# Masked attention with residual and layer norm: straight-line batches, the last attention of a phase moved, maxima ahead of scores

## The chip, the cores and the metric

The kernel runs on one core of one Trainium2 chip. The metric is device time in microseconds (us). TensorE (PE) does the matmuls, VectorE (DVE) the element-wise work on PSUM, ScalarE (ACT) exponentials and copies, GpSimd (POOL) sums over SBUF, and SyncE (SP) issues the transfers.

## The reference

Eight batches of 1024 nodes with 256 features, a boolean adjacency per batch, four heads of 64:

```python
q, k, v = split_heads(x @ Wq), split_heads(x @ Wk), split_heads(x @ Wv)
sim = einsum('bhid,bhjd->bhij', q, k) * 64 ** -0.5
sim = where(adj[:, None], sim, -finfo.max)
out = einsum('bhij,bhjd->bhid', softmax(sim, -1), v)
x = layernorm(x + merge_heads(out) @ Wo + bo)        # no scale or shift, eps 1e-5
```

All in float32. The adjacency has about 8 neighbours per row. x and adj are also handed in with rows and columns swapped.

## The kernel before

A batch is two phases of two heads each (`pp` 0 and 1; here: even and odd phase), so there are 16 phases. A phase walks over 8 key tiles `j` of 128. For each tile and each half `f` of the 1024 queries a *score* block `("s", (j, f))` is made with keys on the partitions: the two heads' matmuls go to two PSUM banks, each as three products of high and low parts (L314) and one product that subtracts the row maximum `mrow` (L318). VectorE adds the transposed mask (L455), ScalarE takes the exponential into `probs` (L635), GpSimd sums `probs` over the tiles (L811).

The maxima have to be there before a phase starts. They are made one phase ahead: `("max", (i, f))` multiplies only the high parts with queries on the partitions (L340), and VectorE adds the mask and reduces (L476). After tile 7, VectorE reduces to `m` (L484); `("mt", 0)` transposes `m` (L345), VectorE and ScalarE spread it into the two halves of `mrow` (L490, L650), and the score blocks of the next phase wait for that.

`("att", j)` multiplies `probs` of tile j with the values (L330); it stands one tile behind its scores, and attention 7 (`att_before`) in tile 0 of the next phase, followed on ScalarE by `raw`, which empties the attention's banks. The extra blocks of a tile are: `prj`, a projection of the next batch's queries or keys (L350), split by ScalarE into a high part (L656) and by VectorE into a low part (L499); `v`, the values (L358, copied by ScalarE, L662); `l`, the row sums of the phase before (L368); `o`, a part of the output (L378), which VectorE adds to the residual (L507) and prepares for the layer norm (L511); `agg`, the joined statistics (L516, then two small activations L675 and L677); `scale`, the normalised rows on ScalarE (L683); `conv`, masks from bytes on ScalarE (L624).

One list for each phase, `phase_order`, sets this order by hand, and TensorE, VectorE and ScalarE all walk through it in that order. PSUM has 6 banks in a ring (`BankRing`): a score or maxima block takes the next two, any other block the next one, and TensorE waits until the last user of the bank is done with it: for maxima that is VectorE's reduction, for scores the exponential, for a projection the low part, for `v` the copy. A block that is absent in the first or last batch still moves the ring on. As a tile has four blocks of two banks, the fourth of them always takes the banks of the first.

Batch 0 and batch 7 are written out, and batches 1 to 6 are three turns of a loop with two batches in a turn (`drive`). In the loop semaphores are waited for against registers, with an extra semaphore instruction behind some (`wait_apart`).

Of the kernel before, what the change touches and what calls it, by code (L numbers as in the profile page):

```python
# [56 lines left out]
class BankRing:  # L57


    def __init__(self, banks):  # L60
        self.banks, self.n, self.held = banks, 0, [None] * len(banks)

    def restart(self, b):

        self.n = 0
        self.held = [(kind, idx, b - 1, pp) for kind, idx, _, pp in self.held]

# [14 lines left out]
def masked_attention_residual_norm(nc, xt, x, adj, adjt, wq, wk, wv, wo, bo, out):  # L82
# [4 lines left out]
    T = N // P  # L87
# [12 lines left out]
    with ExitStack() as ctx:  # L100
# [6 lines left out]
        def sem(name):  # L107
# [44 lines left out]

        names = ("wq_in wk_in wv_in wo_in bias_in xt0_in xt1_in adj_in0 adj_in1 adj_in2 adj_in3 x_in out_st w_pool apart "
                 "ident_set const_set sel_set st_full pv_done max_full mt_full prj_full v_full l_full o_full "
# [61 lines left out]

        def drive(engine, body, ring=None):

            if ring is not None:
                ring.restart(0)  # L220
            body(0, 0, True, False)
            with engine.Fori(0, (B - 2) // 2) as turn:
                b = turn * 2 + 1
                if ring is not None:
                    ring.restart(b)
                body(b, 1, False, False)
                body(b + 1, 0, False, False)
            if ring is not None:
                ring.restart(B - 1)
            body(B - 1, 1, False, True)  # L230

        def wait_apart(engine, semaphore, value):
            engine.wait_ge(semaphore, value)
            if not isinstance(value, int):
                engine.sem_inc(S["apart"], 1)

# [3 lines left out]
        def _(sp):  # L240
            def load_adj(b, c, transposed):
                g = 4 * transposed + c
                if not (isinstance(b, int) and b == 0 and g < 4):
                    wait_apart(sp, S["conv"], b * 8 + (g - 3))
                src = (adjt_v if transposed else adj_v)[b, c]
                sp.dma_start(adj_u8[g % 4][:], src).then_inc(adj_in[g % 4], 16)

            def load_xt(b, f):

                if not (isinstance(b, int) and b == 0):  # L250
                    wait_apart(sp, S["prj_full"], n_prj(b * 2 - 1, 2 * f + 1))
                    wait_apart(sp, S["v_full"], n_four(b - 1, 2 * f + 1))
                fs = slice(f * HALF, (f + 1) * HALF)
                sp.dma_start(xt_sb[:, :, fs], xt_v[b][:, :, fs]).then_inc(xt_in[f], 16)

            def store(b):
                for f in range(2):
                    wait_apart(sp, S["y_done"], b * T + (T // 2) * (f + 1))
                    h = slice(f * T // 2, (f + 1) * T // 2)
                    sp.dma_start(out_v[b][:, h], y[:, h]).then_inc(S["out_st"], 16)  # L260

            def body(b, par, first, last):
                if not last:
                    load_xt(b + 1, 0)
                    for c in range(3):
                        load_adj(b + 1, c, False)
                    load_xt(b + 1, 1)
                    load_adj(b + 1, 3, False)
                    for c in range(4):
                        load_adj(b + 1, c, True)  # L270
                if not first:
                    store(b - 1)
                    wait_apart(sp, S["out_st"], b * 32)
                sp.dma_start(y[:], x_v[b]).then_inc(S["x_in"], 16)
# [10 lines left out]
            for c in range(4):  # L285
                load_adj(0, c, True)
            drive(nc.sync, body)
            store(B - 1)
# [3 lines left out]
        def _(pe):  # L292
# [27 lines left out]
            def attend(s, pp, j):  # L320
                if j == 0 and not (isinstance(s, int) and s == 0):
# [114 lines left out]
            pe.wait_ge(S["sel_set"], 6)  # L436
            drive(nc.tensor, body, ring)
            attend(2 * B - 1, 1, T - 1)
            ring.restart(B)
            for f in range(2):  # L440
# [8 lines left out]
        def _(dve):  # L449
# [17 lines left out]
            def maxima(s, b, i, f, banks):  # L467

                if f == 0:
                    if i % 2 == 0:  # L470
                        dve.wait_ge(S["conv"], n_conv(b, i // 2, False))
                    if i == 0 and not (isinstance(s, int) and s == 0):
                        dve.wait_ge(S["m_done"], s * 2)
                for h in range(2):
                    wait_apart(dve, S["max_full"], n_max(s, i, f, h))
                    nc.vector.tensor_tensor_reduce(  # L476
                        out=banks[h][:], in0=banks[h][:], in1=mask_n[:, i, f * HALF:(f + 1) * HALF], scale=1.0,
                        scalar=-3.0e38, op0=ALU.add, op1=ALU.max, accum_out=mx[:, i, h, f:f + 1]).then_inc(S["max_red"], 1)
                if i == T - 1 and f == 1:
                    dve.wait_ge(S["max_red"], n_max(s, i, 1, 1))  # L480
                    if not (isinstance(s, int) and s == 0):
# [31 lines left out]
            def aggregate(b, tiles):  # L513
                wait_apart(dve, S["y_stat"], b * T + tiles.stop)
                for t in range(T)[tiles]:
# [62 lines left out]
            for kind, idx, pp in PROLOGUE:  # L578
# [5 lines left out]
                elif kind == "max":  # L584
                    maxima(0, 0, *idx, banks)
            drive(nc.vector, body, ring)

            ring.restart(B)
            (bank, _), = ring.take("l", 0, B, 0)
# [22 lines left out]
        def _(act):  # L612
            ring = BankRing(all_banks)

            def convert(b, c, transposed):
                g = 4 * transposed + c
                act.wait_ge(adj_in[g % 4], b * 32 + 16 * (g // 4 + 1))
                if not (isinstance(b, int) and b == 0):
                    if transposed:
# [23 lines left out]
            def rows(s, bank):  # L643

                if isinstance(s, int) and s == 0:
                    act.wait_ge(S["sel_set"], 6)
# [11 lines left out]
            def values(b, c, bank):  # L658
                act.wait_ge(S["v_full"], n_four(b, c))
                if not (isinstance(b, int) and b == 0):  # L660
                    act.wait_ge(S["pv_done"], n_tile(b * 2 - 1, 2 * c + 1))
                nc.scalar.copy(v_sb[:, 2 * c:2 * c + 2, :], bank[:].rearrange("p (t d) -> p t d", t=2)).then_inc(S["v_ready"], 1)  # L662

            def row_sums(s, f, bank):
                act.wait_ge(S["l_full"], n_half(s, f))
                if f == 0 and not (isinstance(s, int) and s == 0):
                    act.wait_ge(S["n_done"], s)
# [60 lines left out]
            for kind, idx, pp in PROLOGUE:  # L728
# [6 lines left out]
                elif kind == "v":  # L735
                    values(0, idx, banks[0])
            drive(nc.scalar, body, ring)
            ring.restart(B)
            raw_step(2 * B - 1, 1, B, False)
# [12 lines left out]
        def _(pool):  # L752
# [27 lines left out]
            def deviation(b):  # L780

                def link(n):
                    wait_apart(pool, S["y_rstd"], b * 7 + n)

# [39 lines left out]

            drive(nc.gpsimd, body)
            normalise(2 * B - 1, 1, slice(HALF, N))
# [27 lines left out]
```

## Time and profile before

| | us |
|---|---|
| time of the kernel, median of 3 runs | 983.66 (981.65 to 985.69) |
| the profiled execution | 983.75 |
| its span, first to last instruction | 982.0 |
| mean granted TensorE clock, of full speed | 0.974 |
| busy: PE, DVE, ACT, POOL | 898.4, 779.5, 585.1, 670.5 |

An engine is busy while one of its instructions runs. PEld is TensorE's weight load, which overlaps with its matmuls. In a timeline row the bracket at the end is the idle time of that engine just before the row, and which instruction ended it; "issue" means that nothing in the profile explains it. Rows of several instructions give their number (x4) and the time over all of them; the two heads' matmuls of a pair overlap, and so do neighbouring rows by a few hundredths.

### The profile page before, as it was taken

The numbers are of one execution on the slowest core, as the hardware profiler recorded it, in microseconds if no ns is written. First come the engines' busy times: TensorE is split into PE (matmuls) and PEld (weight loads), VectorE is DVE, ScalarE is ACT, GpSimd is POOL, SyncE is SP. The second block draws the span as 40 slices with busy tenths as digits, with TensorE's granted clock in tenths as the row PEclk, the third lists the DMA queues.
The fourth block names the chain that finished last, engine by engine and source line by source line (L and its number), as shares of the span: only waits on it lengthen the run. The fifth ranks groups of instructions, "written<-read, shape, count | busy, mean of one in ns | idle before, by whom it ended". The sixth has DMA issues, their size and how long they took to land.

```text
span 982.0 us, 15840 instructions
## 1 busy us (share of the span) xinstructions
PE 898.4 (91%) x4504; PEld 454.5 (46%) x4504; DVE 779.5 (79%) x1840; ACT 585.1 (60%) x906; POOL 670.5 (68%) x237
## 2 busy tenths in 40 slices
PE   7898999999999997999999999699999999999874
PEld 2544444455444453444444454345454454455433
DVE  4988787888878875788787877578878788889686
ACT  3555757547665574746766476464767547663651
POOL 0057596937978398593988739688497956979523
PEclk9999999999999998999999999899999999999997
DMA  4210111000410003100040000400004000110021
GB/s 155 76 43 23 54 54 33 23 14 10 136 48 22 12 23 121 44 22 12 22 141 21 22 12 22 140 25 22 13 22 150 23 12 12 49 38 1 1 86 43
DMA packets 39853, 44.24 MB, mean 45 GB/s; under 512 B 1744, under 2 KB 35664, under 8 KB 39760
## 3 DMA queue, kind: packets, MB, share of 16 engines
q1 hardware_dynamic: 39760, 43.13, 13.8%
q8 instruction: 43, 0.70, 0.3%
q14 instruction: 50, 0.41, 0.1%
HBM read 34.73 MB, written 8.39 MB: 44 GB/s over the span
## 4 chain that ended last, share of the span: by engine, by line
PE 70%; DVE 15%; issue 8%; ACT 4%; DVEq 1%; DMA 1%; SPq 0%; ACTq 0%
PE ot_ps L330 23%; PE ps L350 12%; PE ps L314 11%; DVE ps L476 7%; PE ps L340 7%; PE ps L378 6%; PE ps L358 6%; PE ps L318 3%; ACT staged L656 3%; PE ps L368 3%; DVE ps L455 2%; DVE mx L476 1%; DVE y L507 1%; DVE psums L464 1%; DVE mrow L490 1%
## 5 line engine op out<-in xcount | busy, mean ns | idle before, releaser
L811 POOL TENSOR_TENSOR psums<-psums,probs 128x2048 f32<-128x2048 f32 x90 | 410.2, 4558 | 53.3 <-ACT probs L635 49.5
L635 ACT ACTIVATE probs<-ps 128x512 f32<-128x512 f32 x512 | 296.3, 597 | 171.6 <-DVE ps L455 169.9
L476 DVE CUSTOM_DVE_ANT_0 ps<-ps,mask_n 128x512 f32<-128x512 f32 x512 | 342.4, 713 | 60.1 <-PE ps L340 54.1
L455 DVE TENSOR_TENSOR ps<-ps,mask_t 128x512 f32<-128x512 f32 x512 | 322.8, 698 | 14.3 <-PE ps L318 13.9
L314 PE MATMUL ps<-staged 64*128 64x512 f32 x1536 | 238.1, 414 | 41.2 <-DVE mrow L490 30.8
L330 PE MATMUL ot_ps<-probs,v_sb 128*64 128x512 f32 x1024 | 250.1, 609 | 0.1
L811 POOL TENSOR_TENSOR psums<-probs 128x2048 f32<-128x2048 f32 x15 | 68.9, 4593 | 204.4 <-PE ps L368 153.4
L314 PEld LDWEIGHTS ps<-staged 64*128 64x128 f32 x1536 | 146.0, 191 | 99.0 <-issue 37.0
L340 PE MATMUL ps<-staged 64*128 64x512 f32 x512 | 125.1, 483 | 14.3 <-DVE mx L476 6.2
L499 DVE TENSOR_TENSOR staged<-ps,staged 128x512 fp32r<-128x512 f32 x64 | 44.3, 691 | 90.0 <-ACT staged L656 90.0
L330 PEld LDWEIGHTS ot_ps<-probs,v_sb 128*64 128x64 f32 x1024 | 62.6, 137 | 110.0 <-issue 107.0
L340 PEld LDWEIGHTS ps<-staged 64*128 64x128 f32 x512 | 49.9, 186 | 126.2 <-issue 69.8
L318 PE MATMUL ps<-mrow,sel 64*128 64x512 f32 x512 | 106.3, 404 | 0.0
L656 ACT CAST staged<-ps 128x512 fp32r<-128x512 f32 x64 | 37.5, 586 | 79.9 <-PE ps L350 79.9
L476 DVE DVE_READ_ACCUMULATOR2_ANT mx<- 128x1 f32 x512 | 72.8, 142 | 0.0
L350 PE MATMUL ps<-xt_sb,wq 128*128 128x512 f32 x128 | 65.1, 632 | 6.6 <-DMA xt_sb<-in_xt_dram 6.6
L624 ACT ACTIVATE mask_n<-adj_u 128x2048 bf16<-128x2048 uint8 x32 | 61.2, 1911 | 7.3 <-DMA adj_u<-in_adj_dram 7.3
L378 PE MATMUL ps<-wo,ot 128*128 128x256 f32 x256 | 61.8, 397 | 4.0 <-DVE ot L597 4.0
L350 PE MATMUL ps<-xt_sb,wk 128*128 128x512 f32 x128 | 64.3, 625 | 0.1
L358 PE MATMUL ps<-wv,xt_sb 128*128 128x256 f32 x256 | 63.8, 392 | 0.1
L624 ACT ACTIVATE mask_t<-adj_u 128x2048 bf16<-128x2048 uint8 x32 | 60.9, 1907 | 0.0
L358 PEld LDWEIGHTS ps<-wv,xt_sb 128*128 128x128 f32 x256 | 46.0, 189 | 29.9 <-ACT probs L635 22.5
(65 smaller groups left out, 622.1 us busy)
## 6 DMA issues: line engine op xcount, KB each, us to landing
xt_sb<-in_xt_dram SPq DMA_DIRECT2D x16, 512.0 KB, 4.1
adj_u<-in_adj_dram SPq DMA_DIRECT2D x32, 256.0 KB, 5.9
adj_u<-in_adjt_dram SPq DMA_DIRECT2D x32, 256.0 KB, 2.7
y<-in_x_dram SPq DMA_DIRECT2D x8, 1024.0 KB, 5.6
out_dram<-y SPq DMA_DIRECT2D x16, 512.0 KB, 3.0
wq<-in_wq_dram SPq DMA_DIRECT2D x1, 256.0 KB, 2.9
wk<-in_wk_dram SPq DMA_DIRECT2D x1, 256.0 KB, 5.3
wv<-in_wv_dram SPq DMA_DIRECT2D x1, 256.0 KB, 6.5
```

What stands on the lines that cost most here:

```text
L314: nc.tensor.matmul(banks[h][:], keys[own, js], queries[own, fs], start=keys is hi[r][1] and queries is hi[r][0], stop=False)
L318: nc.tensor.matmul(banks[h][:], sel[own], mrow[own, fs], start=False, stop=True).then_inc(S["st_full"], 1)
L330: last = nc.tensor.matmul(ot_ps[h * DH:(h + 1) * DH, f], v_sb[:, j, c:c + DH], probs[j % RING][:, h, fs], start=(j == 0), stop=(j == T - 1))
L340: nc.tensor.matmul(banks[h][:], hi[r][0][own, i * P:(i + 1) * P], hi[r][1][own, f * HALF:(f + 1) * HALF], start=True, stop=True).then_inc( ...
L350: last = nc.tensor.matmul(bank[:], w_sb[which][:, kt, pp * P:(pp + 1) * P], xt_sb[:, kt, f * HALF:(f + 1) * HALF], start=(kt == 0), stop=( ...
L358: last = nc.tensor.matmul(bank[:, t * D:(t + 1) * D], xt_sb[:, kt, j * P:(j + 1) * P], w_sb[2][:, kt, :], start=(kt == 0), stop=(kt == KT ...
L378: last = nc.tensor.matmul(bank[:, t * D:(t + 1) * D], ot[:, kt, i * P:(i + 1) * P], w_sb[3][:, kt, :], start=(kt == 0), stop=(kt == KT - 1))
L455: nc.vector.tensor_tensor(out=banks[h][:], in0=banks[h][:], in1=mask_t[:, j, f * HALF:(f + 1) * HALF], op=ALU.add).then_inc(S["masked"], 1)
L476: nc.vector.tensor_tensor_reduce(out=banks[h][:], in0=banks[h][:], in1=mask_n[:, i, f * HALF:(f + 1) * HALF], scale=1.0, scalar=-3.0e38, o ...
L624: nc.scalar.activation(dst, adj_u8[g % 4][:], ACT.Copy, bias=-BIG, scale=BIG).then_inc(S["conv"], 1)
L635: nc.scalar.activation(probs[j % RING][:, h, f * HALF:(f + 1) * HALF], banks[h][:], ACT.Exp, scale=SCALE).then_inc(S["p_ready"], 1)
L811: nc.gpsimd.tensor_tensor(out=psums[:], in0=(probs[0] if j == 1 else psums)[:], in1=probs[j % RING][:], op=ALU.add).then_inc(S["sum_done"], 1)
```

## The change

Three things. All eight batches are written out, so all waits are on constants and `BankRing.restart` and `wait_apart` go. In each tile both maxima blocks come ahead of both score blocks. Attention 7 and `raw` move to the end of their own phase, right behind attention 6 and ahead of `mt`, and `v` 3 or `o` 3 (`begin`) comes behind `mt`. With it the other extras move to other tiles, attention waits for each half of `probs` by itself, GpSimd normalises after its first sum instead of its second, SP loads the first half of the transposed x one batch ahead, and the exponentials of tiles 4 to 7 repeat their ring wait for the second half.

```diff
@@ phase_order
+    begin = {0: [("v", 3)], 1: [("o", 3)]}[pp]
     extra = {
-        0: {0: [("v", 3)], 2: [("prj", 0)], 3: [("prj", 1)], 4: [("prj", 2)], 5: [("prj", 3)],
-            6: [("o", 0), ("o", 1)], 7: [("o", 2), ("o", 3)]},
-        1: {0: [("prj", 0)], 1: [("agg", 0)], 2: [("v", 0)], 3: [("prj", 1), ("scale", 0)], 4: [("v", 1), ("scale", 2)],
-            5: [("prj", 2), ("scale", 4)], 6: [("v", 2), ("scale", 6)], 7: [("prj", 3)]},
+        0: {0: [("prj", 0)], 2: [("prj", 1)], 3: [("prj", 2)], 4: [("prj", 3)], 5: [("o", 0)], 6: [("o", 1), ("o", 2)]},
+        1: {0: [("agg", 0), ("prj", 0)], 2: [("v", 0)], 3: [("prj", 1), ("scale", 0)], 4: [("v", 1), ("scale", 2)],
+            5: [("prj", 2), ("prj", 3), ("scale", 4)], 6: [("v", 2), ("scale", 6)]},
     }[pp]
-    order = [("mt", 0)]
+    order = [("att_before", 7), ("raw", 0), ("mt", 0)] + begin
     for j in range(8):
-        order += [("max", (j, 0)), ("s", (j, 0)), ("s", (j, 1)), ("max", (j, 1))]
-        order += [("att", j - 1)] if j else [("att_before", 7), ("raw", 0)]
+        order += [("max", (j, 0)), ("max", (j, 1)), ("s", (j, 0)), ("s", (j, 1))]
+        if j:
+            order.append(("att", j - 1))
...
@@ drive, now for every engine
-            body(0, 0, True, False)
-            with engine.Fori(0, (B - 2) // 2) as turn:
-                b = turn * 2 + 1
...
-                body(b, 1, False, False)
-                body(b + 1, 0, False, False)
...
-            body(B - 1, 1, False, True)
+            for b in range(B):
+                body(b, b % 2, b == 0, b == B - 1)
...
@@ SP, body
                 if not last:
-                    load_xt(b + 1, 0)
+                    if first:
+                        load_xt(b + 1, 0)
...
+                    if b + 2 < B:
+                        load_xt(b + 2, 0)
                 if not first:
                     store(b - 1)
...
@@ PE, attend
-                pe.wait_ge(S["p_ready"], n_unit(s, j, 1, 1))
                 for f in range(2):
+                    pe.wait_ge(S["p_ready"], n_unit(s, j, f, 1))
...
@@ ACT, exp
-                if f == 0 and not (isinstance(s, int) and s == 0 and j < RING):
+                if f == 0 and s > 0 or j >= RING:
...
@@ POOL, body
-                        if j == 2 and not (first and pp == 0):
+                        if j == 1 and not (first and pp == 0):
```

## Rows read from the trace of the kernel before

**Rows 1.** The page: its span, and its share line of PE.

```profile
span 982.0 us, 15840 instructions
...
PE 898.4 (91%) x4504; PEld 454.5 (46%) x4504; DVE 779.5 (79%) x1840; ACT 585.1 (60%) x906; POOL 670.5 (68%) x237
```

**Rows 2.** Groups of instructions by line: busy us, mean ns | idle before, releasers.

```profile
L314 PE MATMUL ps<-staged 64*128 64x512 f32 x1536 | 238.1, 414 | 41.2 <-DVE mrow L490 30.8 <-ACT probs L635 6.7 <-DVE mx L476 0.4
...
L340 PEld LDWEIGHTS ps<-staged 64*128 64x128 f32 x512 | 49.9, 186 | 126.2 <-issue 69.8 <-DVE mx L476 46.5 <-ACT probs L635 6.9
```

**Rows 3.** Phases: window, us, PE, PEld, DVE, ACT, POOL busy, PEclk, DMA share, GB/s.

```profile
147.53:207.11 59.58, 56.79 (x290) 28.82 (x290) 48.95 (x114) 35.16 (x52) 46.92 (x13) 1.00 0.09 28
...
207.11:263.72 56.61, 54.28 (x274) 26.66 (x273) 45.45 (x113) 38.48 (x62) 39.04 (x18) 0.97 0.08 26
...
381.58:448.01 66.43, 60.22 (x289) 30.46 (x289) 48.34 (x112) 34.57 (x51) 46.99 (x13) 0.92 0.18 56
...
448.01:503.23 55.22, 52.88 (x274) 25.94 (x273) 45.35 (x113) 38.48 (x62) 39.02 (x18) 1.00 0.08 27
...
620.68:686.43 65.75, 58.38 (x289) 30.00 (x289) 48.35 (x112) 34.46 (x51) 47.34 (x13) 0.95 0.18 58
```

**Rows 4.** Timeline of two tiles, TensorE: start us, us, instruction.

```profile
230.16 0.50 PE L340 MATMUL ps<-staged 64*128 64x512 f32 x2
...
232.37 0.45 PE L340 MATMUL ps<-staged 64*128 64x512 f32 x2
...
232.74 1.94 PE L330 MATMUL ot_ps<-probs,v_sb 128*64 128x512 f32 x8
...
234.61 1.98 PE L350 MATMUL ps<-xt_sb,wk 128*128 128x512 f32 x4
...
236.52 0.50 PE L340 MATMUL ps<-staged 64*128 64x512 f32 x2
...
239.31 0.51 PE L340 MATMUL ps<-staged 64*128 64x512 f32 x2
```

**Rows 5.** The same two tiles on VectorE and ScalarE.

```profile
230.85 0.70 DVE L476 CUSTOM_DVE_ANT_0 ps<-ps,mask_n 128x512 f32<-128x512 f32 x1 [1.27 <-PE ps L340]
...
236.63 0.59 ACT L656 CAST staged<-ps 128x512 fp32r<-128x512 f32 x1 [1.36 <-PE ps L350]
...
237.86 0.69 DVE L476 CUSTOM_DVE_ANT_0 ps<-ps,mask_n 128x512 f32<-128x512 f32 x1
...
239.11 2.52 DVE L455 TENSOR_TENSOR ps<-ps,mask_t 128x512 f32<-128x512 f32 x4
...
239.88 2.39 ACT L635 ACTIVATE probs<-ps 128x512 f32<-128x512 f32 x4 [1.67 <-DVE ps L455]
```

**Rows 6.** Timeline of TensorE in a tile behind two output blocks.

```profile
198.11 0.50 PE L340 MATMUL ps<-staged 64*128 64x512 f32 x2
...
201.06 0.50 PE L340 MATMUL ps<-staged 64*128 64x512 f32 x2 [0.58 <-DVE mx L476]
```

**Rows 7.** Timeline of TensorE: a held score group, and the next.

```profile
54.15 0.96 PE L314 MATMUL ps<-staged 64*128 64x512 f32 x6 [0.18 <-DVE mx L476]
...
55.16 0.89 PE L314 MATMUL ps<-staged 64*128 64x512 f32 x6
```

**Rows 8.** Timeline of a phase border.

```profile
263.52 0.27 PE L345 MATMUL ps<-ident,m 128*80 128x128 f32 x1
...
265.66 1.12 ACT L650 ACTIVATE mrow<-ps,place 80x128 fp32r<-80x128 f32 x4 [1.35 <-DVE mrow L490]
...
265.77 0.96 PE L314 MATMUL ps<-staged 64*128 64x512 f32 x6 [1.55 <-DVE mrow L490]
```

**Rows 9.** Timeline of VectorE: the statistics joined.

```profile
223.27 0.64 DVE L516 BATCH_NORM_AGGREGATE mv<-stats 128x2 f32<-128x6 f32 x8
```

**Rows 10.** Timeline of VectorE at a turn of the loop.

```profile
385.69 0.69 DVE L490 TENSOR_TENSOR mrow<-ps,place 80x512 fp32r<-80x512 f32 x1 [4.89 <-issue]
```

**Rows 11.** Timeline of TensorE: the border inside batch 0.

```profile
94.66 0.97 PE L314 MATMUL ps<-staged 64*128 64x512 f32 x6 [0.44 <-DVE mrow L490]
```

More of the change, by code:

```diff
@@ L61, in __init__ @@
         self.banks, self.n, self.held = banks, 0, [None] * len(banks)
-    def restart(self, b):
-        self.n = 0
-        self.held = [(kind, idx, b - 1, pp) for kind, idx, _, pp in self.held]
     def skip(self, kind):
@@ L215, in present, with drive @@
             return True
-        def drive(engine, body, ring=None):
-            if ring is not None:
-                ring.restart(0)
-            body(0, 0, True, False)
-            with engine.Fori(0, (B - 2) // 2) as turn:
-                b = turn * 2 + 1
-                if ring is not None:
-                    ring.restart(b)
-                body(b, 1, False, False)
-                body(b + 1, 0, False, False)
-            if ring is not None:
-                ring.restart(B - 1)
-            body(B - 1, 1, False, True)
[L232 to L235, printed above, removed]
+        def drive(body):
+            for b in range(B):
+                body(b, b % 2, b == 0, b == B - 1)
         block = ctx.enter_context(nc.Block())
@@ L242, in load_adj @@
                 g = 4 * transposed + c
-                if not (isinstance(b, int) and b == 0 and g < 4):
-                    wait_apart(sp, S["conv"], b * 8 + (g - 3))
+                if b > 0 or g >= 4:
+                    sp.wait_ge(S["conv"], b * 8 + (g - 3))
                 src = (adjt_v if transposed else adj_v)[b, c]
@@ L248, in load_xt @@
             def load_xt(b, f):
-                if not (isinstance(b, int) and b == 0):
-                    wait_apart(sp, S["prj_full"], n_prj(b * 2 - 1, 2 * f + 1))
-                    wait_apart(sp, S["v_full"], n_four(b - 1, 2 * f + 1))
+                if b > 0:
+                    sp.wait_ge(S["prj_full"], n_prj(b * 2 - 1, 2 * f + 1))
+                    sp.wait_ge(S["v_full"], n_four(b - 1, 2 * f + 1))
                 fs = slice(f * HALF, (f + 1) * HALF)
@@ L257, in store @@
                 for f in range(2):
-                    wait_apart(sp, S["y_done"], b * T + (T // 2) * (f + 1))
+                    sp.wait_ge(S["y_done"], b * T + (T // 2) * (f + 1))
                     h = slice(f * T // 2, (f + 1) * T // 2)
@@ L286, in _ @@
                 load_adj(0, c, True)
-            drive(nc.sync, body)
+            drive(body)
             store(B - 1)
@@ L320, in attend @@
             def attend(s, pp, j):
-                if j == 0 and not (isinstance(s, int) and s == 0):
+                if j == 0 and s > 0:
                     pe.wait_ge(S["ot_raw"], n_half(s - 1, 1))
@@ L436, in _ @@
             pe.wait_ge(S["sel_set"], 6)
-            drive(nc.tensor, body, ring)
+            drive(body)
             attend(2 * B - 1, 1, T - 1)
-            ring.restart(B)
             for f in range(2):
@@ L471, in maxima @@
                         dve.wait_ge(S["conv"], n_conv(b, i // 2, False))
-                    if i == 0 and not (isinstance(s, int) and s == 0):
+                    if i == 0 and s > 0:
                         dve.wait_ge(S["m_done"], s * 2)
                 for h in range(2):
-                    wait_apart(dve, S["max_full"], n_max(s, i, f, h))
+                    dve.wait_ge(S["max_full"], n_max(s, i, f, h))
                     nc.vector.tensor_tensor_reduce(
@@ L480, in maxima @@
                     dve.wait_ge(S["max_red"], n_max(s, i, 1, 1))
-                    if not (isinstance(s, int) and s == 0):
+                    if s > 0:
                         dve.wait_ge(S["mt_full"], s)
@@ L513, in aggregate @@
             def aggregate(b, tiles):
-                wait_apart(dve, S["y_stat"], b * T + tiles.stop)
+                dve.wait_ge(S["y_stat"], b * T + tiles.stop)
                 for t in range(T)[tiles]:
@@ L585, in _ @@
                     maxima(0, 0, *idx, banks)
-            drive(nc.vector, body, ring)
-            ring.restart(B)
+            drive(body)
             (bank, _), = ring.take("l", 0, B, 0)
@@ L617, in convert @@
                 act.wait_ge(adj_in[g % 4], b * 32 + 16 * (g // 4 + 1))
-                if not (isinstance(b, int) and b == 0):
+                if b > 0:
                     if transposed:
@@ L643, in rows @@
             def rows(s, bank):
-                if isinstance(s, int) and s == 0:
+                if s == 0:
                     act.wait_ge(S["sel_set"], 6)
@@ L659, in values @@
                 act.wait_ge(S["v_full"], n_four(b, c))
-                if not (isinstance(b, int) and b == 0):
+                if b > 0:
                     act.wait_ge(S["pv_done"], n_tile(b * 2 - 1, 2 * c + 1))
@@ L665, in row_sums @@
                 act.wait_ge(S["l_full"], n_half(s, f))
-                if f == 0 and not (isinstance(s, int) and s == 0):
+                if f == 0 and s > 0:
                     act.wait_ge(S["n_done"], s)
@@ L736, in _ @@
                     values(0, idx, banks[0])
-            drive(nc.scalar, body, ring)
-            ring.restart(B)
+            drive(body)
             raw_step(2 * B - 1, 1, B, False)
@@ L782, in link @@
                 def link(n):
-                    wait_apart(pool, S["y_rstd"], b * 7 + n)
+                    pool.wait_ge(S["y_rstd"], b * 7 + n)
                 pool.wait_ge(S["near_done"], b * 2 + 2)
@@ L823, in body @@
                                                 op=ALU.add).then_inc(S["xb_done"], 1)
-            drive(nc.gpsimd, body)
+            drive(body)
             normalise(2 * B - 1, 1, slice(HALF, N))
```

4 lines of the change are left out of this document (2 added, 2 removed).

## The prediction

> **What bounds the kernel now.** I read the page first. TensorE (PE) is busy 91% of the span, VectorE (DVE) 79% [rows 1]: the program is TensorE's queue, and a change is worth what it does to the idle time in that queue. The groups by line say what that idle time is: the first score matmuls of a phase wait 30.8 us for `mrow`, and the weight loads of the maxima matmuls wait 46.5 us for VectorE's maxima [rows 2]. The second is the one to remember. Next, the stage table: an undisturbed even phase takes 59.6 us, an odd one 56.6 us (55.2 where the clock stays whole), and the two even phases behind a turn of the loop 66.4 and 65.8 us [rows 3].
>
> Then two tiles in the timeline. A tile is maxima group M0, scores S0, S1, maxima M1, attention of the tile before, extra block. I measure from M0 to the next M0. Six banks go round in pairs, so the fourth pair of a tile always gets M0's banks and must wait until VectorE has reduced M0. Behind a `v` block M0 starts at 230.16, VectorE takes it up at 230.85 (0.69 later), the fourth group starts at 232.37, attention 0.37 later and lasts 1.87, the extra block 1.91: 6.36 us in all [rows 4, 5]. Behind a projection ScalarE's high part and VectorE's low part come first, so VectorE takes M0 up 1.34 us after its start, and the fourth group starts 1.45 us after that (237.86 to 239.31) [rows 4, 5]; behind two output blocks M0 to fourth is 2.95 us, which less 1.45 makes 1.50 [rows 6]. So the path through a tile is: M0, VectorE's two reductions, fourth group, attention, extra. Today the fourth group is M1, the short one (about 0.4 us).
>
> **The change, part by part.**
>
> *1. Maxima ahead of scores.* The order becomes M0, M1, S0, S1, and the bank ring is untouched: the fourth group is now S1. Two things follow. Ahead of the fourth group TensorE has M0, M1, S0 to do, about 1.6 us (today 2.2, from 230.16 to 232.37), while VectorE gives M0's banks back after 0.69+1.45 = 2.14 us at the earliest. And S1 behind a wait takes 1.01 us to the next group (54.15 to 55.16) [rows 7] where M1 took 0.4. A tile behind `v` or row sums is 0.69+1.45+1.01+1.87 = 5.02 us plus its extra block (today 6.36-1.91 = 4.45); behind a projection 5.67 (today 5.06). Each tile loses 0.58 us on average. VectorE's total work is the same, and it has 1.27 us of slack ahead of M0 [rows 5], but that does not help: it cannot take up M0 before M0 exists. Tiles 1 to 7 of both phases of a batch: 14 x 0.58 = **+8.1 us**. Bounds: 0.51 each if the cold start of S1 costs nothing (2.14-1.63), 0.65 if the separate waits of attention for its two halves cost 0.07.
>
> By the Trainium skill (Perfetto Trace Analysis, Matmuls) independent matmul groups should rotate through PSUM banks so that the emptying of one overlaps the matmuls of the next. This trace agrees, with the 46.5 us above: the ring does rotate, but the new order leaves less TensorE work (1.6 us for 2.2) between a pair's filling and its reuse. The rule gives no number of its own here.
>
> *2. Where the extras go.* A tile whose M0 stands behind an output block has VectorE late by 1.50 instead of 0.69. Outputs move from two double blocks (tiles 6, 7) to tile 5 (one), tile 6 (two), and the start of the odd phase (one). Among tiles 1 to 7 there are as many behind a projection as before (seven), and one more behind an output: **+0.8**.
>
> *3. The phase border.* Today: transposition of the maxima at 263.52, M0, then a wait of 1.55 us for `mrow`, S0 at 265.77 [rows 8]. M0 of tile 1 comes about 8.6 us after the transposition in an even phase and 10.1 in an odd one, 1.4 of it the slow clock (56.61 against 55.22) [rows 3]. The change joins attention 7 to attention 6, ahead of the transposition, and puts `v` or `o` 3 behind it. These cover `mrow`: ScalarE had its half ready 3.26 us after the transposition [rows 8], and the new S1 of tile 0 comes no earlier than 0.2+1.9+2.14 = 4.2. So the `mrow` wait goes. In its place: attention 7 now waits for the exponentials of tile 7. VectorE's four masks of a tile take 2.52 us and ScalarE's last exponential ends 0.64 us after the last mask [rows 5]. In tile 7 the masks begin after both maxima and the reduction to `m`, at 0.69+2.51+0.4 = 3.6 us from M0; the last exponential ends at 6.7. Attention 6 ends at 5.0, so attention 7 ends near 7.7 instead of 6.9: 0.8 us of waiting, and 2.68 from the end of attention 6 to that of attention 7.
> Tile 0 has no attention any more, and is then short on TensorE (0.69+1.45+1.01+1.93 = 5.08 us with its projection, 5.89 behind an output), while VectorE needs 4.9 us from 0.69 on and ScalarE's queue holds four exponentials ahead of the projection's high part. The last ends at 6.3, high part 6.9, low part 7.5: VectorE takes up M0 of tile 1 2.46 us after its start instead of 1.34. In the odd phase the output block makes it 0.8 later, and the statistics (0.64 us on VectorE [rows 9], then two small activations, near 0.6) stand ahead of the high part: 3.1 instead of 1.34. Sum of an even border with tile 0, the moved projection taken off: 2.68+0.2+1.92+5.08-1.93 = 7.95, +1.12 = 9.1 (today 8.6). Odd, the moved output taken off: 2.68+0.2+5.89 = 8.77, +1.75 = 10.5 (today 10.1). **+0.9 per batch**; the saved `mrow` waits and slow-clock stretch are used up. Without part 1 of the change the joined attention would gain.
>
> *4. No loop.* At a turn VectorE idles 4.89 us for nothing that the trace shows [rows 10]. Two turns: (66.4-59.6)+(65.8-59.6) = **-13.0 us** [rows 3]. Batches 0 and 7 run straight already and show no such idle, so I expect none in a straight program. Dropping the register waits gains nothing, as neither VectorE nor SP is what TensorE waits for there.
>
> The Trainium skill (Runtime: NRT & Kernel Launch, Instruction fetch mechanics) says that a taken branch outside the current pages forces a fetch before execution goes on. The trace agrees in kind, with the 4.89 us; the sum above is from the phases.
>
> *5. Hidden moves.* The first half of the transposed x is loaded a batch ahead on SP, as projection 0 now stands in tile 0; it is asked for at tile 4 of the phase before, more than 20 us early. It now stands ahead of the stores, which wait for later work anyway. GpSimd normalises one step earlier, 11 us in which sums 2 and 3 slip; the exponentials that wait for these are those of tiles 6 and 7, over 20 us later. ScalarE's extra waits are for things long done. All 0; if one showed, 1 us per phase.
>
> **Sum.** Batches 1 to 6: 6 x (8.1+0.8+0.9) = 58.8. Batch 0: the same 8.1, and at its borders, where only 0.44 us of `mrow` wait can go [rows 11], about 2.4: +10.5. Batch 7: with no projections its tiles are VectorE's (5.0 us each) in both orders, and the wait for `mrow` goes: +0.2. Last phase, without attention in its tile 0: -1.0. Turns -13.0. Total +55.5 on the profiled run's 983.75 us (span 982.0 and 1.75 around it; the median of the runs shown is 983.66): **1039 us**. With both ends of part 1 (112 tiles x 0.07) this is 1031 to 1047; without the tile 0 delays of part 3 (14 x 1.2) 1022.
>
> **The rivals.**
> - *A, faster.* The fourth group isn't held, because M0's banks come back in time: then turns -13.0, `mrow` waits outside the turns -21 (30.8 less the two at the turns, taken as 4.9 each [rows 2, 10]), four slow-clock stretches -5.6, attention 7's waits +12: 956 us. For it: VectorE idles ahead of M0. Against: 2.14 us needed, 1.6 there. It decides in the one wait ahead of S1: at under 0.2 us per tile (27 us over 126 tiles) the change wins. 9%.
> - *B, slower by less.* The tiles lose, but tile 0's delays don't show and the borders gain their 3 us per batch: 1005 to 1022. 20%.
> - *C, slower by more.* The slow clock, which today follows a 1.7 us stop behind the output blocks, follows the new stops too (1.3 us ahead of S1 in tile 7, then attention 7's). 1.4 us at 6 to 14 borders: 1048 to 1059. 13%.
> - *D, the straight program starves for instructions* under the large transfers: 4.9 us at each of seven batch borders, 1073. Batches 0 and 7 speak against it. 3%.
> - *My forecast*, 1022 to 1048: 55%.
>
> Range 1010 to 1054. A measurement of this kernel tells 0.5% (5 us) from no change. Faster by more: 9%; within: 2%; slower: 89%.
>
> **What would show it.** TensorE idle ahead of the line-314 matmuls, released by VectorE's maxima, near 0.5 to 1.3 us in almost every tile, some 60 us in total, while the maxima's own matmuls no longer wait for VectorE; even and odd phases near 63 us each; no idle "issue" of 5 us; no wait for `mrow`, but one for exponentials ahead of attention 7. I am wrong if tiles behind `v` still take 6.4 us, or if the tile grows and the idle time has another releaser than VectorE's line 476.

## The result

The changed kernel takes 1062.0 us (median of 4 runs, 1060.3 to 1063.8) against 984.7 us for the kernel before (median of 4 runs made beside them; the three runs given above had 983.66): 1.079 times the time before, 95% interval 1.0756 to 1.0823. The forecast was slower, 1039 us with a range to 1054: the sign is as forecast, the size is 23 us too small, and the hold that was forecast is there but is only part of what the new order costs (experiments 5 and 6). The page of the changed kernel, its span, the busy times and three groups of part 5 (columns as before; L459 is the maxima reduction that was L476, L298 the score matmul that was L314, L324 the maxima matmul that was L340):

```profile
span 1059.4 us, 13315 instructions
...
PE 923.7 (87%) x4504; PEld 452.1 (43%) x4504; DVE 777.9 (73%) x1840; ACT 576.5 (54%) x906; POOL 667.5 (63%) x237
...
L298 PE MATMUL ps<-staged 64*128 64x512 f32 x1536 | 249.7, 426 | 100.6 <-DVE staged L482 48.0
...
L298 PEld LDWEIGHTS ps<-staged 64*128 64x128 f32 x1536 | 142.2, 188 | 202.0 <-issue 73.5
...
L324 PEld LDWEIGHTS ps<-staged 64*128 64x128 f32 x512 | 40.8, 184 | 88.9 <-issue 66.6
```

Each engine executes the same matmuls and vector instructions as before [rows 1]. The 2525 instructions fewer are not among these: they went with the loop (experiment 3, where only the loop goes, has 13251 in all). TensorE's share fell from 91% to 87%: the new time is idle time. It sits ahead of the scores (41.2 us of idle ahead of their matmuls before [rows 2], 100.6 now). The list of waits of the changed kernel names two releasers (engine and line that waited, what for, total us, times, longest):

```profile
PEld ps L298 <- DVE mx L459: 65.5, 107, 1.3
PE ps L298 <- DVE staged L482: 48.0, 49, 1.8
...
PE ps L298 <- DVE mx L459: 15.8, 34, 0.9
```

For the scores' weight loads the first maxima are named 107 times, 65.5 us, where before the same wait stood ahead of the maxima's loads, 46.5 us [rows 2]. For the score matmuls themselves it is the low part of the projection (L482, before L499) that is named most, 48.0 us. Now the timeline of TensorE in three tiles of the changed kernel, to hold against [rows 4]:

```profile
300.89 0.74 PE L324 MATMUL ps<-staged 64*128 64x512 f32 x4
301.74 0.96 PE L298 MATMUL ps<-staged 64*128 64x512 f32 x6
...
303.09 0.97 PE L298 MATMUL ps<-staged 64*128 64x512 f32 x6 [0.15 <-DVE mx L459]
...
304.22 1.94 PE L314 MATMUL ot_ps<-probs,v_sb 128*64 128x512 f32 x8
306.09 1.98 PE L334 MATMUL ps<-xt_sb,wk 128*128 128x512 f32 x4
308.00 0.73 PE L324 MATMUL ps<-staged 64*128 64x512 f32 x4
...
315.78 0.73 PE L324 MATMUL ps<-staged 64*128 64x512 f32 x4
317.34 0.96 PE L298 MATMUL ps<-staged 64*128 64x512 f32 x6 [0.83 <-DVE staged L482]
...
318.65 0.96 PE L298 MATMUL ps<-staged 64*128 64x512 f32 x6
...
319.77 1.94 PE L314 MATMUL ot_ps<-probs,v_sb 128*64 128x512 f32 x8
```

A tile behind row sums takes 308.00-300.89 = 7.11 us (6.36 before), one behind values 6.99 (6.36 before: 236.52-230.16 [rows 4]), one behind a projection 315.78-308.00 = 7.78 (7.02 before: from 236.52 [rows 4] to the next M0 of that timeline at 243.54). The second score group (303.09) starts 2.20 us after M0 and attention 1.13 after that. The bracket of 0.15 hides most of the hold: idle time is counted from the modelled end of the matmul before. The start-to-start distance shows it: 303.09-301.74 = 1.35 us, where scores follow scores after 0.93 in the stream before (230.50 to 231.43 in the timeline of [rows 4]). In the projection's tile the long bracket is ahead of the first scores and names the low part: with the new order it is the first scores that stand on the bank of the extra block, where before it was the second ones (count the ring on: nine banks for a tile with one extra, six in the ring). The second group then waits for the first maxima as well, at 318.65. Which of the two holds costs what is asked in experiments 5 and 6.

Even phases take 64.5 us and odd ones 63.1 where the clock stays whole (the prediction had near 63 for each; before 59.6 and 55.2 [rows 3]).

### The profile page after: what moved, and what is told of

Its sections match the earlier page's. It is cut to its first block, busy times and chain, and to the rows that moved or that the text cites. A ratio compares the mean times of both kernels' runs of the same rounds, so it can differ in the third digit from the quotient of the medians.

```text
span 1059.4 us, 13315 instructions
## 1 busy us (share of the span) xinstructions
PE 923.7 (87%) x4504; PEld 452.1 (43%) x4504; DVE 777.9 (73%) x1840; ACT 576.5 (54%) x906; POOL 667.5 (63%) x237
## 4 chain that ended last, share of the span: by engine, by line
PE 62%; DVE 22%; ACT 11%; issue 5%; DMA 0%; ACTq 0%; DVEq 0%; SPq 0%
PE ot_ps L314 18%; PE ps L298 15%; DVE ps L459 10%; PE ps L334 9%; ACT probs L617 7%; PE ps L362 6%; PE ps L342 5%; PE ps L302 4%; DVE staged L482 3%; ACT staged L638 3%; PE ps L324 3%; PE ps L352 3%; DVE ps L438 2%; DVE y L490 1%; DVE mx L459 1%
## 5 line engine op out<-in xcount | busy, mean ns | idle before, releaser
L617 ACT ACTIVATE probs<-ps 128x512 f32<-128x512 f32 x512 | 290.1, 597 | 337.6 <-DVE ps L438 331.8
L459 DVE CUSTOM_DVE_ANT_0 ps<-ps,mask_n 128x512 f32<-128x512 f32 x512 | 337.3, 721 | 85.9 <-PE ps L324 85.8
L298 PE MATMUL ps<-staged 64*128 64x512 f32 x1536 | 249.7, 426 | 100.6 <-DVE staged L482 48.0
L314 PE MATMUL ot_ps<-probs,v_sb 128*64 128x512 f32 x1024 | 255.5, 616 | 5.9 <-ACT probs L617 4.2
L298 PEld LDWEIGHTS ps<-staged 64*128 64x128 f32 x1536 | 142.2, 188 | 202.0 <-issue 73.5
L482 DVE TENSOR_TENSOR staged<-ps,staged 128x512 fp32r<-128x512 f32 x64 | 44.2, 691 | 107.5 <-ACT staged L638 107.4
L314 PEld LDWEIGHTS ot_ps<-probs,v_sb 128*64 128x64 f32 x1024 | 62.0, 138 | 143.1 <-issue 107.0
L302 PE MATMUL ps<-mrow,sel 64*128 64x512 f32 x512 | 110.4, 400 | 0.0
L324 PE MATMUL ps<-staged 64*128 64x512 f32 x512 | 100.1, 453 | 7.2 <-ACT probs L617 6.1
L324 PEld LDWEIGHTS ps<-staged 64*128 64x128 f32 x512 | 40.8, 184 | 88.9 <-issue 66.6
L459 DVE DVE_READ_ACCUMULATOR2_ANT mx<- 128x1 f32 x512 | 71.7, 140 | 0.0
L302 PEld LDWEIGHTS ps<-mrow,sel 64*128 64x128 f32 x512 | 56.5, 191 | 5.0
```

The source lines that it names most:

```text
L298: nc.tensor.matmul(banks[h][:], keys[own, js], queries[own, fs], start=keys is hi[r][1] and queries is hi[r][0], stop=False)
L302: nc.tensor.matmul(banks[h][:], sel[own], mrow[own, fs], start=False, stop=True).then_inc(S["st_full"], 1)
L324: nc.tensor.matmul(banks[h][:], hi[r][0][own, i * P:(i + 1) * P], hi[r][1][own, f * HALF:(f + 1) * HALF], start=True, stop=True).then_inc( ...
L459: nc.vector.tensor_tensor_reduce(out=banks[h][:], in0=banks[h][:], in1=mask_n[:, i, f * HALF:(f + 1) * HALF], scale=1.0, scalar=-3.0e38, o ...
L617: nc.scalar.activation(probs[j % RING][:, h, f * HALF:(f + 1) * HALF], banks[h][:], ACT.Exp, scale=SCALE).then_inc(S["p_ready"], 1)
```

## The experiments

Each time is a median; the ratio is to the kernel before, run beside it, with its 95% interval.

**1. Only the tile order,** in the kernel before, loop and all:

```diff
-        order += [("max", (j, 0)), ("s", (j, 0)), ("s", (j, 1)), ("max", (j, 1))]
+        order += [("max", (j, 0)), ("max", (j, 1)), ("s", (j, 0)), ("s", (j, 1))]
```

> The kernel before with one edit: both maxima blocks ahead of both score blocks in every tile; loop, extras and attention 7 as before. Theory T (the fourth group of a tile is now scores, held for VectorE's first maxima, and slower behind the hold): the tile behind values grows from 6.4 to 7.1 us and that behind a projection from 7.0 to 7.8, as in the changed kernel, so 14 tiles x 0.77 x 7 batches = 75 us: 1055 to 1070 us. Rival R (the tile order is worth only the 0.58 us per tile that was forecast, and the rest of the loss comes from the moved extras and the joined attention): 57 us, 1035 to 1048. Rival A (the order costs nothing, the loss is all elsewhere): 985.

Measured: 1068.8 us, ratio 1.0879 (1.0844 to 1.0915): 85 us slower by this line alone. That is at T's upper end, and beyond R. Its tiles grow by 0.70 us, to 7.05 behind row sums and values and 7.70 behind a projection, which is 59 us over 84 tiles (2 to 7 of 14 phases). The borders pay too. With both maxima first, the first scores of a phase stand on the bank of the transposition, which is free only when ScalarE has done its half of `mrow`, where before they needed VectorE's half alone. The line's group in this kernel:

```profile
L314 PE MATMUL ps<-staged 64*128 64x512 f32 x1536 | 254.4, 436 | 113.7 <-ACT mrow L650 44.2 <-DVE staged L499 36.8 <-DVE mx L476 11.7
```

44.2 us for ScalarE's `mrow`, against 30.8 for VectorE's before [rows 2].

**2. All but the tile order:** the changed kernel with that line put back.

> The changed kernel with the old order inside a tile (maxima, scores, scores, maxima); straight batches, joined attention and moved extras stay. Theory T: tiles fall back to 6.4 and 7.0 us, 75 us less than 1062: 980 to 992 us. Rival R (moved extras and joined attention carry a good part of the loss): 1000 to 1020. Rival A: 1062, no change.

Measured: 970.3 us, ratio 0.9857 (0.9833 to 0.988): 92 us less than the changed kernel and 10 below T's range. R and A fall. Against this kernel, which has everything but the order in common with the changed one, the order costs the same in every kind of tile: 7.11 us against 6.41 behind row sums, 6.99 against 6.31 behind values, 7.78 against 7.09 behind a projection. The other parts of the change are together a gain of 13 us.

**3. Only the straight program:** `phase_order`, loads, attention's wait and GpSimd's step as before, `drive` and the constant waits as in the change.

> The kernel before with all eight batches written out and nothing else (order, extras, waits of attention, loads and GpSimd steps as before). Both theories: the two turns of the loop give back 13.0 us, 969 to 974 us, and no idle time of VectorE as long as 4.9 us without a releaser. If the straight program starves for instructions, 984 or more.

Measured: 969.0 us, ratio 0.9853 (0.9831 to 0.9876): 14.5 us less. The straight program doesn't starve. With experiment 2 this says that the joined attention and the moved extras are worth 970.3-969.0 = +1.3 us in the old tile, which can't be told from nothing.

**4. Output block 3 ahead of attention 7** in the changed kernel:

```diff
-    order = [("att_before", 7), ("raw", 0), ("mt", 0)] + begin
+    order = [("att_before", 7), ("raw", 0), ("mt", 0)] + begin if pp == 0 else begin + [("att_before", 7), ("raw", 0), ("mt", 0)]
```

The reason is a wait that the prediction missed: the odd border of the changed kernel, TensorE and ScalarE.

```profile
349.69 0.30 PE L329 MATMUL ps<-ident,m 128*80 128x128 f32 x1
349.83 1.89 PE L362 MATMUL ps<-wo,ot 128*128 128x256 f32 x8
351.65 0.73 PE L324 MATMUL ps<-staged 64*128 64x512 f32 x4
351.81 1.07 ACT L673 COPY ot<-ot_ps 128x512 f32<-128x512 f32 x2 [3.19 <-PE ps L362]
352.77 1.13 ACT L632 ACTIVATE mrow<-ps,place 80x128 fp32r<-80x128 f32 x4
353.96 0.96 PE L298 MATMUL ps<-staged 64*128 64x512 f32 x6 [1.58 <-ACT mrow L632]
```

`raw` overwrites `ot`, which output 3 still reads. So ScalarE sits 3.19 us until the output block is done, and `mrow` is queued behind it: the block that should cover `mrow` delays it.

> The changed kernel with the fourth output block moved from behind the transposition to ahead of attention 7 in the odd phases. In the changed kernel ScalarE's copy of the attention waits at an odd border until that output block has read the tile it overwrites, and the second half of mrow stands behind the copy on ScalarE, so the first scores wait 1.58 us. Theory T: that wait goes, and the output block covers the wait of attention 7 for the exponentials: 1.6 to 2.5 us at each of 7 odd borders, 1044 to 1051 us. Rival (mrow then waits for its own chain, transposition, VectorE, ScalarE, with no block in between to cover it): within 4 us of 1062.

Measured: 1046.2 us, ratio 1.0636 (1.0608 to 1.0663): 16 us less than the changed kernel. Odd phases fall from 63.1 to 60.5 us, even ones, which now hold the block, rise from 64.5 to 65.8; that is 1.3 us per batch. Most of the rest is the clock: in batches 1 to 6 the changed kernel has six stretches of 3.4 us at the lower clock (1.2 GHz), which cost it some 6 us, and this one none; the mean of the profiled runs rose from 0.980 to 0.990. The first scores still wait 1.34 us for `mrow` there, so the theory had the sum right and its place only in part.

**5 and 6. The first maxima's reduction cut short,** in the changed kernel and, as a control, in the kernel before (`no_mask` is a tile of zeros):

```diff
+                    w = HALF // 2 if f == 0 else HALF
                     nc.vector.tensor_tensor_reduce(
-                        out=banks[h][:], in0=banks[h][:], in1=mask_n[:, i, f * HALF:(f + 1) * HALF], scale=1.0,
+                        out=banks[h][:, :w], in0=banks[h][:, :w], in1=(no_mask[:] if f == 0 else mask_n[:, i, HALF:N]), scale=1.0,
```

> The changed kernel with VectorE's reduction of the first maxima block of each tile cut to half its columns and to a mask of zeros (so a quarter of the columns is left out of the row maxima and the rest of that half is taken unmasked; every matmul and every other instruction stays). It shortens only what holds the fourth group, by 0.6 us. Theory T (the hold by the first maxima is the greater part of the loss of a tile): a tile behind values goes from 7.1 to 6.5 us, one behind a projection from 7.8 to 7.45 (its first scores are held by the low part anyway), one behind an output down by 0.6: 50 to 60 us less than 1062, 1000 to 1012. Rival H (scores in the fourth place are slow by themselves, held or not): 1045 or more.

> The same cut reduction in the kernel before, as a control: same columns left out. Theory T: tiles behind values are TensorE's own time and stay at 6.4 us; those behind a projection or an output were held by the first maxima and lose 0.3 to 0.6 us (64 and some 14 of them): 955 to 965 us. So the cut gives about 20 to 30 us here and twice that in the changed kernel. Rival H: the same gain in both.

Measured: 1007.3 us (55 less than the changed kernel) and 954.5 us (31 less than the 985.1 of the kernel before beside it; ratio 0.9702, 0.9674 to 0.973). The first is inside T's range, the second half a microsecond below it. H, the same gain in both, is out. The timeline of TensorE with the cut, in the changed kernel, with one line of its list of waits, and then in the kernel before:

```profile
284.92 0.73 PE L325 MATMUL ps<-staged 64*128 64x512 f32 x4
285.77 0.96 PE L299 MATMUL ps<-staged 64*128 64x512 f32 x6
...
286.77 0.88 PE L299 MATMUL ps<-staged 64*128 64x512 f32 x6
...
287.82 1.94 PE L315 MATMUL ot_ps<-probs,v_sb 128*64 128x512 f32 x8
...
291.60 0.73 PE L325 MATMUL ps<-staged 64*128 64x512 f32 x4
...
299.02 0.73 PE L325 MATMUL ps<-staged 64*128 64x512 f32 x4
...
PE ps L299 <- DVE staged L484: 48.0, 49, 1.5
```

```profile
220.60 0.50 PE L341 MATMUL ps<-staged 64*128 64x512 f32 x2
...
226.91 0.51 PE L341 MATMUL ps<-staged 64*128 64x512 f32 x2
...
233.53 0.50 PE L341 MATMUL ps<-staged 64*128 64x512 f32 x2
```

In the changed kernel the tiles are 6.68 us behind row sums and 7.42 behind a projection instead of 7.11 and 7.78. In the kernel before they are 6.31 behind values and 6.62 behind a projection instead of 6.36 and 7.02. So behind a projection the cut gives nearly the same in both kernels (0.36 and 0.40), and the new order costs 0.80 us with the cut and 0.76 to 0.79 without it: there the hold by the first maxima is not what the order adds. What stays is the wait of the first scores for the low part, 48.0 us with the cut as without it, which now stands ahead of two score groups instead of one. Behind row sums, where the kernel before has 6.36 and with the cut 6.30, half of what the order adds goes: 0.38 of 0.75 us is left.

Over the whole kernel, 1007.3-954.5 = 53 us are left between the two kernels with the cut, where 77 were without it. With the 14.5 us that the straight program gives (experiment 3) the order still costs some 67 us of 92. T's word that the first maxima are the greater part of a tile's loss does not follow from its two ranges having been met or nearly met; by the two cuts, what the order adds to the hold by the first maxima is worth about a quarter (55-31 = 24 us). That the bank of the extra block is the rest is read from the rows; no run gives the first scores another bank and leaves all else.

With the cut the second score group isn't held, and scores to attention still takes 1.05 us (286.77 to 287.82), where scores to scores in a stream takes 0.93. Held, it is 1.13 here and 1.01 in [rows 7]: 0.12 us more in both cases when attention follows scores. The two separate waits of attention aren't the cause, as experiment 1, where it waits once, has 1.13 too.

**7. Old tile order and output 3 ahead,** the edits of 2 and 4 together.

> The changed kernel with the old order inside a tile and the fourth output block ahead of attention 7 in odd phases (both edits of the two earlier runs, 970.2 and 1046.2). If they add up, 970.2 less 16: 954 us. If the saved 16 us came from the order with both maxima ahead, where the first scores stand on the bank of the transposition, 965 to 970.

Measured: 969.3 us, ratio 0.9842 (0.9814 to 0.987): 1.0 us under experiment 2, which can't be told from nothing. The two edits don't add up. The second alternative of the expectation holds.

**8. Extra blocks ahead of attention,** on top of 7:

```diff
+        order += extra.get(j, [])
         if j:
             order.append(("att", j - 1))
         if j == 1:
             order += [("l", 0), ("l", 1)]
-        order += extra.get(j, [])
```

> The kernel of the third run of this call with one more edit: in each tile the extra block (projection, values, output) stands ahead of attention, not behind it; the row sums stay behind it. Theory T says that the path through a tile is first maxima, VectorE, fourth group, attention, extra, and that the high and low parts of a projection delay VectorE by 0.65 us because they come just ahead of the next maxima. With attention (1.87 us) between them that delay is covered: tiles behind a projection fall from 7.0 to 6.4 us and those behind outputs by 0.8: 30 to 45 us less than the third run of this call, 910 to 935. Rival (VectorE's order or ScalarE's exponentials of the tile delay the high part by as much): within 10 us of the third run.

(The third run that it speaks of is experiment 7.)

Measured: 992.3 us, ratio 1.0087 (1.0059 to 1.0115), 23 us more than experiment 7. A miss, even by the rival. TensorE's timeline there:

```profile
285.58 0.48 PE L324 MATMUL ps<-staged 64*128 64x512 f32 x2
286.80 1.98 PE L334 MATMUL ps<-xt_sb,wk 128*128 128x512 f32 x4 [0.74 <-ACT probs L617]
288.71 1.94 PE L314 MATMUL ot_ps<-probs,v_sb 128*64 128x512 f32 x8
290.58 0.50 PE L324 MATMUL ps<-staged 64*128 64x512 f32 x2
```

The low part is covered now. But the extra block's bank is that of the tile's own first scores, and it must wait for their exponential: at the end of the tile attention had covered that.

**9. Extra blocks between the first maxima and the first scores,** on top of experiment 3:

```diff
+        order += [("max", (j, 0))] + inner.get(j, []) + [("s", (j, 0)), ("s", (j, 1)), ("max", (j, 1))]
+        order += [("att", j - 1)] if j else [("att_before", 7), ("raw", 0)]
...
+        0: {0: [("prj", 0)], 2: [("prj", 1)], 4: [("prj", 2)], 5: [("prj", 3)], 6: [("o", 0), ("o", 1)], 7: [("o", 2), ("o", 3)]},
+        1: {0: [("prj", 0)], 2: [("prj", 1)], 3: [("v", 0)], 4: [("prj", 2)], 5: [("v", 1)], 6: [("prj", 3)], 7: [("v", 2)]},
```

> The straight program with the old order (969.0 us) and one idea from the runs so far: projections, outputs and values 0 to 2 stand between the first maxima and the first scores of a tile, instead of at its end; values 0 to 2 and projections are spread anew over tiles 0 to 7 since a value block needs attention of the tile before; values 3, row sums, statistics and scaling stay behind attention; SP loads the first half of the transposed x as in the changed kernel. Theory T (path: first maxima, VectorE, fourth group): the extra block's 1.9 us on TensorE covers the 2.14 us in which VectorE gives back the first maxima's banks, the high and low parts get done beside the scores, and the block covers the wait for mrow too: tiles at TensorE's own 6.4 us, 0.6 less at 56 projections, 0.75 less at 14 double outputs, 1.6 less at 14 borders: 900 to 925 us. Rival (moving an extra block gives a new hold by the bank ring, as it did ahead of attention, where it stood on a bank that the exponentials still held): 960 to 1000.

Measured: 938.0 us, ratio 0.9519 (0.9491 to 0.9547), 31 us under experiment 3 and 47 under the kernel before. It is the fastest kernel of this study. It misses T's range by 13 us on the slow side, but the rival by 22.

```profile
271.17 1.98 PE L335 MATMUL ps<-xt_sb,wk 128*128 128x512 f32 x4
273.09 0.97 PE L299 MATMUL ps<-staged 64*128 64x512 f32 x6
...
275.05 0.41 PE L325 MATMUL ps<-staged 64*128 64x512 f32 x2
275.39 1.94 PE L315 MATMUL ot_ps<-probs,v_sb 128*64 128x512 f32 x8
277.26 0.50 PE L325 MATMUL ps<-staged 64*128 64x512 f32 x2
277.99 0.96 PE L299 MATMUL ps<-staged 64*128 64x512 f32 x6 [0.24 <-ACT probs L618]
...
282.27 0.49 PE L325 MATMUL ps<-staged 64*128 64x512 f32 x2
282.69 1.99 PE L335 MATMUL ps<-xt_sb,wq 128*128 128x512 f32 x4
...
288.76 0.50 PE L325 MATMUL ps<-staged 64*128 64x512 f32 x2
```

A tile with a projection takes 288.76-282.27 = 6.49 us (T had 6.4). The tile without an extra block (277.26 to 282.27) is VectorE's, 5.0 us. Of the idle time ahead of the score matmuls 1.2 us in all is put down to the first maxima here, and of that ahead of their weight loads 24.0. The blocks were also spread over other tiles than in experiment 3, and the transposed x is loaded earlier; what the place inside the tile gives by itself wasn't measured apart.

**10. The same with both maxima ahead of both scores:** maxima, extra, maxima, scores, scores.

> The kernel with the extra blocks inside the tile (938.0 us), and in it both maxima blocks ahead of both score blocks, so that scores are again the last pair before attention: first maxima, extra block, second maxima, scores, scores. Theory T (the loss of the maxima-first order is the hold, which an extra block between now covers, plus about 0.12 us in which attention starts later behind scores than behind maxima): at most 126 x 0.12 = 15 us and some wait for mrow at the borders: 945 to 960 us. Rival (the order itself costs what it cost in the old tile, 85 to 92 us): 1020 or more.

Measured: 976.7 us, ratio 0.9907 (0.9882 to 0.9933): 39 us above experiment 9, between T and the rival. Less than half of the 85 to 92 us is left. That fits a loss by holds that an extra block between the maxima can cover; it doesn't tell the hold by the first maxima from that by the extra block's bank, as both changed. T didn't foresee that another hold takes their place; the group of the score matmuls in this kernel:

```profile
L299 PE MATMUL ps<-staged 64*128 64x512 f32 x1536 | 236.3, 409 | 50.3 <-ACT probs L618 14.9 <-DVE staged L483 12.3 <-ACT v_sb L645 11.0
```

The last scores now stand on the extra block's bank and wait for its low part or its copy.

## Why the prediction was right and where it was short

The forecast for the profiled run was 1039 us and it took 1061.3, 22 more. The step that failed is the price of a tile in part 1, 0.58 us against 0.75 measured; batch 7 and the clock, which the sum took as nearly nothing, make most of the rest. The phases of the profiled run, from transposition to transposition, held against those of the kernel before with the prediction's terms added, give the account:

| | forecast, us | took, us | difference |
|---|---|---|---|
| batch 0 with the start | 157.8 | 156.1 | -1.8 |
| batches 1 to 6 at full clock | 755.7 | 765.4 | +9.8 |
| their slow-clock stretches | in the line above | 6.2 | +6.2 |
| batch 7 | 124.1 | 131.6 | +7.6 |

- *Part 1, the tile.* That the order makes the kernel slower, and by holds ahead of the scores, is shown: experiments 1 and 2 put 85 and 92 us on this one line. The term was mis-sized: over tiles 2 to 7 the mean is 0.75 us (0.63 behind values, 0.75 behind row sums, 0.78 behind a projection, some 0.8 behind outputs). M0 to the fourth group took 2.20 us behind row sums, 2.87 behind a projection and 3.04 to 3.11 behind outputs (the prediction's terms make 2.14, 2.79 and 2.95), and S1 to attention 1.13 instead of 1.01. The 1.01 came from a held score group with *scores* behind it [rows 7]; with attention behind it 0.12 is added. 0.17 x 72 tiles = 12.2 us in batches 1 to 6; the table has 9.8, as the borders came out lower (part 3). The bound of 0.65 per tile was too tight: it took it as given that a group hands over to any other group alike.
- *What part 1 left out.* Its path through a tile has one hold, that of the fourth group by M0. The new order also puts the first scores on the extra block's bank. The path of part 1 is still the one that ends last, so its price was no luck, but the second hold stands close behind it: behind a projection the tile is 7.42 us even with the first maxima cut short (experiment 5), where the kernel before has 7.02. By its own words the forecast is wrong if the idle time ahead of the scores has another releaser than the maxima's reduction; for the score matmuls it largely has (48.0 us for the low part, 15.8 for the maxima), for their weight loads it has not (65.5 us for the maxima, some 60 forecast).
- *Part 2, the extras.* The tile with the double output is among those of part 1. By themselves the extras and the joined attention came out at +1.3 us in the old tile order.
- *Part 3, the border.* Attention 7 waits as said (0.28 us idle and a drawn-out second half; 2.55 us from the end of attention 6 to that of attention 7, forecast 2.68). The step "the `mrow` wait goes" failed at the odd borders: `raw` waits for output 3, and `mrow` behind it, 1.58 us. I had checked when ScalarE could be done with `mrow`, not what stands ahead of it in its queue; and I had held it against S1, where S0, on the bank of the transposition, is the one that needs ScalarE's half. From the transposition to M0 of tile 1 it took 7.18 us in even phases (forecast 7.20) and 8.22 in odd ones (8.01). Tile 1's late start was taken too high (1.12 and 1.75 us; 0.95 and 1.21 measured), so that the borders came out some 0.8 us per batch under the forecast, although a step of theirs failed.
- *The clock.* Rival C came in small: six stretches of slow clock, of 3.4 us each, fall in batches 1 to 6, at phase borders, 6.2 us that the sum had counted as gone.
- *Batch 7.* Its phases took 56.4 and 75.2 us, 131.6 together; before they took 51.7 and 73.2, and the forecast was 0.8 less. The term "its tiles are VectorE's in both orders" holds for three tiles only (4.98 us before, 5.14 to 5.20 now); those behind row sums and outputs are held like all others (the double output tile 8.51 before, 9.75 now), and one stretch of slow clock falls in. In the last phase tile 0 has neither maxima nor attention, and TensorE waits 2.24 us for `mrow`, as before (2.14), and then 2.29 for exponentials (0.16 before). The forecast took the missing attention as time saved; it had been cover.
- *Part 4, the loop.* 14.5 us measured, 13.0 forecast. No idle time of VectorE like that of [rows 10] is left. No run shows a fetch of instructions itself.
- *Part 5.* Nothing of the moved loads, GpSimd's step or ScalarE's extra waits shows; they weren't tried one by one.
- *Rivals.* A (faster) and D are refuted by experiments 1 and 3. B is refuted by the measured time. Whether both maxima first can pay with the hold covered, as A has it, isn't shown: experiment 10 is 8 us faster than the kernel before, but 8 slower than the straight program alone (experiment 3).

## What to carry to other kernels

Where tiles share a ring of PSUM banks, write down which group takes over the banks of which, for every group and not only for the one that waits today, and hold against it how long the other engine needs to give them back; the group that waits should be a short one, and independent work is best put between the two, not behind the waiting one (experiment 9). Every move of a block changes that table for all blocks: three of the orders tried here (experiments 4, 8 and 10) removed one hold and left or made another, and only the start-to-start distances of a tile told what the sum would be. When a wait is to be covered by another block, check also what that block's inputs and outputs keep waiting on the third engine.

## What the runs showed of the hardware

A score block (the matmuls of two heads on 64 rows each) takes 0.93 us to the start of the next when scores follow, and 1.05 when the attention matmuls on 128 rows follow, with no hold in between; behind a hold it is 1.01 and 1.13. Why isn't shown. A loop turn of this program costs 14.5/2 = 7.2 us, with the waits against registers and the slower clock behind the turn (0.92 and 0.95 in [rows 3]) in it; [rows 10] shows 4.9 of it as idle time without a releaser. It is gone when the same batches are written out. The granted clock of the profiled runs differs by a percent or two between orders of the same matmuls (0.974 before, 0.980 changed, 0.990 in experiments 4 and 9).
